# A relational graph-attention layer with 50,000 edges: nodes finished in seven pieces, a later last chain with its maxima in PSUM, and some reciprocal roots on GpSimd

**Profiler page.** One profiled execution on the slowest core, in us unless ns is written; L12 is line 12 of the kernel. 1 busy time (PEld: TensorE's weight loads), 2 busy tenths in 40 slices (PEclk: granted clock), 3 DMA queues, 4 the chain that ended last, 5 costly groups with the idle time before them and its releaser, 6 DMA issues.

```text
span 757.5 us, 13108 instructions
## 1 busy us (share of the span) xinstructions
PE 576.7 (76%) x2918; PEld 407.3 (54%) x2918; DVE 506.2 (67%) x1447; ACT 346.0 (46%) x1148; POOL 408.1 (54%) x425
## 2 busy tenths in 40 slices
PE   4999999999248776878878877877778877676540
PEld 4788888888025544555545545555555554444330
DVE  4542311111257888778989888979778988877877
ACT  2444444444304554454555465455365555445202
POOL 0100000000477777777777777777777777776434
PEclk9999999999657999999999999999999999999765
DMA  9555394444575677766667676677675677752004
GB/s 281 160 201 202 148 302 192 178 190 177 122 189 151 186 190 188 191 180 161 190 188 191 186 190 176 171 188 195 184 196 150 190 194 192 188 137 75 0 0 169
DMA packets 76871, 131.42 MB, mean 173 GB/s; under 512 B 44163, under 2 KB 52904, under 8 KB 73571
## 3 DMA queue, kind: packets, MB, share of 16 engines
q1 hardware_dynamic: 53860, 71.87, 29.7%
q0 software_dynamic: 19168, 55.52, 28.6%
q10 hardware_dynamic: 3766, 3.20, 1.3%
HBM read 97.44 MB, written 33.11 MB: 172 GB/s over the span
## 4 chain that ended last, share of the span: by engine, by line
POOL 31%; PE 26%; issue 24%; DVE 8%; DMA 8%; POOLq 2%; DVEq 1%; ACT 0%; SPq 0%; ACTq 0%
POOL G L464 31%; PE psH L531 19%; DMA G<-table,idx 6%; PE psH L666 3%; PE psE L521 2%; POOLq L460 2%; DVE M L1171 1%; DVE st L1217 1%; DMA Wnat<-in_W 1%; PE psH L501 1%; PE psX L510 1%; DMA sdst_d<-sdo 1%; DVE WTl L914 1%; DVE accW L1190 0%; PE psE L634 0%
## 5 line engine op out<-in xcount | busy, mean ns | idle before, releaser
L464 POOL DMA_INDIRECT G<-table,idx x392 | 376.5, 960 | 283.3 <-DMA sdst_d<-sdo 164.1
L666 PE MATMUL psH<-M,onehot 128*128 128x264 f32 x880 | 259.9, 426 | 76.9 <-DVE M L1171 75.2
L666 PEld LDWEIGHTS psH<-M,onehot 128*128 128x128 f32 x880 | 168.1, 206 | 127.7 <-issue 63.0
L754 ACT ACTIVATE apart<-iota_f,negslot 128x128 f32<-128x128 f32 x440 | 151.9, 393 | 9.2 <-DMA sdst_d<-sdo 5.6
L1171 DVE TENSOR_TENSOR M<-G,psH 128x528 f32<-128x528 f32 x220 | 150.9, 694 | 0.4 <-PE psH L657 0.4
L531 PE MATMUL psH<-WTh,xT 128*128 128x512 f32 x400 | 137.3, 405 | 0.0
L1190 DVE TENSOR_TENSOR accW<-psH,accW 128x264 f32 x220 | 94.5, 430 | 37.8 <-PE psH L666 28.7
L728 ACT COPY hbuf<-psH 128x512 f32<-128x512 f32 x100 | 58.8, 588 | 87.9 <-PE psH L531 87.9
L762 ACT ACTIVATE onehot<-apart 128x256 f32<-128x256 f32 x220 | 88.1, 400 | 3.4 <-PE psH L666 3.4
L531 PEld LDWEIGHTS psH<-WTh,xT 128*128 128x128 f32 x400 | 75.3, 188 | 16.2 <-issue 0.2
L794 ACT COPY ssx<-G 128x16 f32 x220 | 30.2, 204 | 108.8 <-POOLq L455 86.4
(11 more groups left out here) (161 smaller groups left out, 472.4 us busy)
## 6 DMA issues: line engine op xcount, KB each, us to landing
table<-hbuf SPq DMA_DIRECT2D x24, 1088.0 KB, 4.1
drow<-dst_d SPq DMA_DIRECT2D x22, 640.0 KB, 6.5
sdw<-sdst_d SPq DMA_DIRECT2D x220, 48.0 KB
typ<-typ_d SPq DMA_DIRECT2D x44, 160.0 KB, 5.8
G<-table,idx POOLq DMA_INDIRECT x392
msk<-mask_d SPq DMA_DIRECT2D x22, 160.0 KB
xres<-in_x ACTq DMA_DIRECT2D x6, 512.0 KB, 9.2
out<-xres SPq DMA_DIRECT2D x4, 640.0 KB
```

What stands on the lines that cost most here:

```text
L464: nc.gpsimd.indirect_dma_start(G[:, g % RING, t, :], None, table, bass.IndirectOffsetOnAxis(ap=idx[:, g, t:t + 1], axis=0)).then_inc(gath[ ...
L666: mm = nc.tensor.matmul(psP[s % 2][:, 0:ROW], onehot[:, s % HOTS, t, :], M[:, s % MSGS, t, :], start=t == 0, stop=t == T - 1)
L754: a_ = nc.scalar.activation(apart[:, s % 2, t, :], iota_f[:, :], ACT.Abs, bias=negslot[:, s, t:t + 1])
```

**Starting point.**

| what | value |
|---|---|
| median of three runs | 758.91 us (758.23 to 758.96) |
| the profiled execution, its own time | 759.13 us |
| its span in the trace | 757.5 us |
| VectorE, TensorE, GpSimd busy over the span | 506.2, 576.7, 408.1 us |
| last gather issued by GpSimd; last piece landed, first score copied | 691.42 us; 695.18 us |
| chain of the last batch on VectorE, first scan to `dif` | 697.04 to 711.78 us |
| last batch, its first message to its last merge | 713.23 to 736.24 us |
| after the last merge | 736.3 to 757.5 us: VectorE busy 15.71 us, TensorE 0 |
| statistics of five windows: `bn_stats`, `bn_aggr` | 1.72 us, 0.45 us |
| GpSimd: multiply, add of five windows | 2.35 us, 2.67 us |
| ScalarE, GpSimd, VectorE: scale and shift | ten windows 5.02, ten windows 7.69, five windows 1.70 us |
| granted TensorE clock 655 to 692.5, 697 to 713.2, 713.2 to 726.2, 726.2 to 736.3 us | 1.00, 0.62, 0.87, 0.67 |

**Task.**

```python
h_all = jnp.einsum('nf,rof->rno', x, W).reshape(8, 3125, 8, 32)   # x: 3125 x 256, 8 relations
h_src, h_dst = h_all[edge_type, src], h_all[edge_type, dst]       # 50,000 edges, sorted by dst
scores = einsum('ehd,hd->eh', h_src, attn_src) + einsum('ehd,hd->eh', h_dst, attn_dst)
scores = where(scores > 0, scores, 0.2 * scores)
amax = maximum(segment_max(scores, dst), 0.0)
w = exp(scores - amax[dst])
w = w / (segment_sum(w, dst) + 1e-12)[dst]
out = segment_sum(h_src * w[..., None], dst).reshape(3125, 256)
return layernorm(x + out)                                         # over 256, eps 1e-5
```

**Modification.** Windows are stored in seven transfers. The first 15 are finished in three blocks of five: GpSimd divides and adds window by window, takes `var + eps` to the power -0.5, and ScalarE scales them and SyncE stores them while the last batch is still summed. The last ten windows share one Newton chain on VectorE. In the last batch the chain of maxima stands two slots later, its four intermediate rows lie in PSUM, and `slopes`, `crossing` and `shifted` stand behind the loop. The statistics of one window stand in each slot of the last batch. `accW`'s denominator column starts at the epsilon, so that `inverse` is one operation.

```diff
-PARTS = [(0, 5), (5, 5), (10, 5), (15, 5), (20, 4), (24, 1)]
-EARLY = 4
+PARTS = [(0, 5), (5, 5), (10, 5), (15, 3), (18, 3), (21, 2), (23, 2)]
+FINAL = 15
+OUTS = [(0, 5), (5, 5), (10, 5)]
+BY_ACT, BY_POOL, BY_DVE = (15, 4), (19, 2), (21, 4)
+CHAIN, LATE = 6, 8
...
+        fwd_of = lambda b: fwd[:, :] if b < NB - 1 else psX[0][0:BH, 0:GE]
+        ml_of = lambda b: ml[:, :] if b < NB - 1 else psX[0][0:BH, GE:2 * GE]
+        mf_of = lambda b: mf[:, :] if b < NB - 1 else psX[1][0:BH, 0:GE]
+        mx_of = lambda b: mx[:, :] if b < NB - 1 else psX[1][0:BH, GE:2 * GE]
...
# SyncE
+            for w0, n in OUTS:
+                sp.wait_ge(o_act, w0 + n)
+                store_out(w0, n)
+            sp.wait_ge(o_dve, BY_DVE[1])
+            store_out(BY_DVE[0], BY_DVE[1] - 1)
+            for lo, hi in ((0, TAIL_SPRAY), (TAIL_SPRAY, TAIL)):
+                sp.dma_start(out[(WINDOWS - 1) * P + lo:(WINDOWS - 1) * P + hi, :], xres[lo:hi, WINDOWS - 1, :]).then_inc(o_st, 16)
+            sp.wait_ge(o_pool, BY_POOL[1])
+            store_out(*BY_POOL)
...
# GpSimd
+            def normalise(c):
+                w0, n = PARTS[c]
+                pool.wait_ge(rd_made, c + 1)
+                for w in range(w0, w0 + n):
+                    a = accW[:, w, :, 0:D]
+                    nc.gpsimd.tensor_tensor(a, a, rden[:, w, :].unsqueeze(2).to_broadcast([P, H, D]), ALU.mult).then_inc(y_made, 1)
+                for w in range(w0, w0 + n):
+                    pool.wait_ge(y_made, w + 1)
+                    x_ = xres[:, w, :].rearrange("p (h d) -> p h d", h=H)
+                    nc.gpsimd.tensor_tensor(x_, accW[:, w, :, 0:D], x_, ALU.add).then_inc(ysum_made, 1)
+            def roots(c):
+                w0, n = OUTS[c]
+                ws = slice(w0, w0 + n)
+                pool.wait_ge(mv_made, w0 + n)
+                nc.gpsimd.tensor_scalar(vare[:, ws], mv[:, ws, 1], 1.0, LN_EPS, ALU.mult, ALU.add).then_inc(var_made, 1)
+                nc.gpsimd.tensor_scalar(nmean[:, ws], mv[:, ws, 0], -1.0, 0.0, ALU.mult, ALU.add).then_inc(var_made, 1)
+                pool.wait_ge(var_made, 2 * c + 2)
+                nc.gpsimd.tensor_tensor(rstd[:, ws], vare[:, ws], neghalf[:, ws], ALU.pow).then_inc(pow_made, 1)
+                pool.wait_ge(pow_made, c + 1)
+                nc.gpsimd.tensor_tensor(shift[:, ws], nmean[:, ws], rstd[:, ws], ALU.mult).then_inc(dev_made, 1)
...
+            normalise(0)
+            normalise(1)
+            roots(0)
+            normalise(2)
+            normalise(3)
+            roots(1)
+            normalise(4)
+            normalise(5)
+            roots(2)
...
# TensorE
+                        first = CHAIN if b < NB - 1 else LATE
+                        if i == first - 1:
                             logits(b)
+                        if i == first + 1:
                             gather_ends(b)
+                        if i == first + 2:
                             spread_open(b)
                     if b >= 1:
                         if i == 0:
+                            if b == NB:
+                                spread_open(b - 1)
...
# ScalarE
+            for c, (w0, n) in enumerate(OUTS):
+                act.wait_ge(dev_made, c + 1)
+                finish(w0, n)
             act.wait_ge(shift_made, 1)
+            finish(*BY_ACT)
...
# VectorE
-                v.scalar_tensor_tensor(out=xl[:, :], in0=zc[:, :], scalar=NEG_SLOPE, in1=zc[:, :], op0=ALU.mult, op1=ALU.max).then_inc(xl_made, 1)
+                v.scalar_tensor_tensor(out=xl[:, :], in0=zc[:, :] if b < NB - 1 else zT, scalar=NEG_SLOPE, in1=zc[:, :], op0=ALU.mult, op1=ALU.max).then_inc(xl_made, 1)
...
-            inverted = {(NB - 1, 1): 0, (NB - 1, 6): 1, (NB, 1): 2, (NB, 6): 3}
-            measured = {(NB, 3): 0, (NB, 5): 1, (NB, 8): 2}
...
+            slopes(NB - 1)
+            crossing(NB - 1)
+            merge((NB - 1) * B - 1)
+            shifted(NB - 1)
+            inverse(2)
+            statistics(0, 5)
+            for i in range(B):
+                s = (NB - 1) * B + i
+                message(s)
+                if i:
+                    merge(s - 1)
+                if i in (3, 6, 8):
+                    inverse({3: 3, 6: 4, 8: 5}[i])
+                statistics(5 + i, 1)
             merge(STEPS - 1)
-            inverse(4)
-            inverse(5)
-            statistics(3)
-            deviations(0, 0, PARTS[EARLY][0])
-            divide(4)
-            divide(5)
-            statistics(4)
-            statistics(5)
-            deviations(1, PARTS[4][0], WINDOWS)
-            dve.wait_ge(shift_made, 2)
-            for w in range(PARTS[4][0], WINDOWS):
+            inverse(6)
+            statistics(15, 6)
+            divide(6)
+            statistics(21, 4)
+            deviations(FINAL, WINDOWS)
+            dve.wait_ge(shift_made, 1)
+            for w in range(BY_DVE[0], WINDOWS):
```

More of the change, by code:

```diff
@@ L211, in gnn_kernel @@
         vare = sb("vare", [P, WINDOWS])
+        nmean = sb("nmean", [P, FINAL])
+        neghalf = sb("neghalf", [P, FINAL])
         half = sb("half", [P, WINDOWS], I32)
@@ L265, in gnn_kernel @@
         mv_made, root_steps, shift_made, o_st = sem("mv_made"), sem("root_steps"), sem("shift_made"), sem("o_st")
+        neghalf_set, var_made, pow_made, dev_made = sem("neghalf_set"), sem("var_made"), sem("pow_made"), sem("dev_made")
+        last_y, last_ysum = sem("last_y"), sem("last_ysum")
         o_act, o_pool, o_dve = sem("o_act"), sem("o_pool"), sem("o_dve")
@@ L364, in _, with store_out @@
                     load_masks(b + 1)
[L366 to L373, removed]
+            def store_out(w0, n):
+                sp.dma_start(out[w0 * P:(w0 + n) * P, :].rearrange("(w p) f -> p w f", p=P), xres[:, w0:w0 + n, :]).then_inc(o_st, 16)
+            for w0, n in OUTS:
[7 more added lines that the diff above has]
+            store_out(*BY_POOL)
+            sp.wait_ge(o_st, 16 * (len(OUTS) + 5))
         @block.gpsimd
@@ L469, in _ @@
                 arrived(g)
-            for c in range(EARLY):
+            def normalise(c):
                 w0, n = PARTS[c]
[L474 to L481, removed]
+                pool.wait_ge(rd_made, c + 1)
[6 more added lines that the diff above has]
+                    nc.gpsimd.tensor_tensor(x_, accW[:, w, :, 0:D], x_, ALU.add).then_inc(ysum_made, 1)
@@ L482, in _ @@
+            nc.gpsimd.memset(neghalf[:, :], -0.5).then_inc(neghalf_set, 1)
+            pool.wait_ge(neghalf_set, 1)
+            normalise(0)
[7 more added lines that the diff above has]
+            roots(2)
             pool.wait_ge(shift_made, 1)
-            for w in range(PARTS[2][0], PARTS[EARLY][0]):
+            for w in range(BY_POOL[0], BY_POOL[0] + BY_POOL[1]):
@@ L679, in _ @@
                     if b < NB:
-                        if i == 5:
+                        first = CHAIN if b < NB - 1 else LATE
+                        if i == first - 1:
                             logits(b)
-                        if i == 7:
+                        if i == first + 1:
                             gather_ends(b)
-                        if i == 8:
+                        if i == first + 2:
                             spread_open(b)
@@ L827, in _, with finish @@
                             hot(s)
+            def finish(w0, n):
+                for w in range(w0, w0 + n):
+                    nc.scalar.activation(xres[:, w, :], xres[:, w, :], ACT.Identity, bias=shift[:, w:w + 1], scale=rstd[:, w:w + 1]).then_inc(o_act, 1)
+            for c, (w0, n) in enumerate(OUTS):
+                act.wait_ge(dev_made, c + 1)
+                finish(w0, n)
             act.wait_ge(shift_made, 1)
-            for w in range(PARTS[2][0]):
-                nc.scalar.activation(xres[:, w, :], xres[:, w, :], ACT.Identity, bias=shift[:, w:w + 1], scale=rstd[:, w:w + 1]).then_inc(o_act, 1)
+            finish(*BY_ACT)
+            w0, n = BY_ACT
+            act.wait_ge(o_act, w0 + n)
+            act.dma_start(out[w0 * P:(w0 + n) * P, :].rearrange("(w p) f -> p w f", p=P), xres[:, w0:w0 + n, :]).then_inc(o_st, 16)
         @block.vector
@@ L1106, in maxima @@
                 dve.wait_ge(z_mm, b + 1)
-                v.tensor_tensor_scan(fwd[:, :], mask(b, 0), zT, 0.0, ALU.mult, ALU.max).then_inc(fwd_made, 1)
+                v.tensor_tensor_scan(fwd_of(b), mask(b, 0), zT, 0.0, ALU.mult, ALU.max).then_inc(fwd_made, 1)
                 windows_of(b)
@@ L1112, in maxima @@
                 dve.wait_ge(fwd_made, b + 1)
-                v.tensor_tensor_scan(ml[:, ::-1], mask(b, 1)[:, ::-1], fwd[:, ::-1], 0.0, ALU.mult, ALU.max).then_inc(ml_made, 1)
+                v.tensor_tensor_scan(ml_of(b)[:, ::-1], mask(b, 1)[:, ::-1], fwd_of(b)[:, ::-1], 0.0, ALU.mult, ALU.max).then_inc(ml_made, 1)
                 slots_of(b)
@@ L1116, in maxima @@
                 v.tensor_tensor(abS[:, :, :], maskS[:, :].unsqueeze(2).to_broadcast([BH, B, 2]),
```

(79 more changed lines are left out.)

**Predicted.** The 62 us behind the last gather's landing were taken as one serial path through VectorE and TensorE. Four savings, 2.6, 5.3, 2 and 5.4 us, sum to 15.3 us off 758.9, so about 743.6 us; range 739 to 751.

**Effect.** Change in run time: -1.7%.

The kernel after takes 745.89 us (744.7 to 747.11) against 758.8 us for the kernel before: a ratio of 0.983 (0.981 to 0.985), or 12.9 us less. The profiled execution took 746.03 us, with a span of 744.3 us.

The account below looks back on a forecast made before the run.

Parts of the forecast that it names:

- filling the wait for the last gather: Before the last batch: two slots of the previous batch run while VectorE waits for the gather; about 2.6 us off.
- shorter waits of VectorE for GpSimd: In the last chain of maxima: three steps stop waiting for five-window GpSimd instructions; about 5.3 us off.
- a slightly shorter last batch: The last batch's ten slots, 23.0 us before, were taken to need 21 us; 2 us off.
- a shorter end: From the last merge to the end, 21.3 us before, was priced near 15.9 us; about 5.4 us off.
- the three steps that were long before: In the last chain: backward scan 2.80 us, ohB 1.80, rise 2.65; over 6 us of waiting for GpSimd.
- The other side: GpSimd falls behind the slots and VectorE waits over 15 us for its sums, about 760 us; slower had chance 0.03.

**Why the prediction was right, and where its terms were wrong.**

The kernel was forecast at 743.6 us (739 to 751) and measured at 745.9 us, from 758.8. The forecast priced four parts: filling the wait for the last gather, shorter waits of VectorE for GpSimd, a slightly shorter last batch, and a shorter end. All four were there and all the gain lay behind the last gather, as said: 62.3 us became 49.1 us, so 13.2 us against a forecast of 15.3. Nearly all of what is missing is in the end, whose stores were priced too low. That the parts ahead of it came out so close is in part luck, as two that were too high met gains that the forecast had not named.

**The main cause.** Nearly everything behind the last gather is one serial path, and it became shorter by 5.4 us before the last batch, 4.4 us in it and 3.4 us behind it. Three things on VectorE carry most of it. Between the last merge and the last shift it now has one Newton chain where it had two (3.7 us less), two windows to divide where it had five (2.1 us less) and cheaper inverses (0.5 us less): 8.65 us in place of 15.2. This is read from a stretch in which VectorE has no idle time for another engine, and no run undid it. 1.1 of the 3.7 us were waiting of the kind shown next: the first four steps of the old second Newton chain took 0.33 to 0.50 us each beside GpSimd's scaling, and the steps behind them 0.17 us. In the chain ahead of the last batch it waits 1.6 us for GpSimd where it waited 6.2. Two slots that now run in the wait for the last gather take another 1.9 us off it. The rest is 2.3 us in the last batch and 1.0 us of inverses and a wait for TensorE, and 3.1 us were given back behind the last shift. One block of statistics, 2.1 us, only went from the last batch to the time before it.

The wait for GpSimd is shown by experiment. With GpSimd's work on five windows in one instruction again and all else kept, the stretch before the last batch grew by 3.3 us and the kernel took 749.5 us. In that kernel VectorE's one-column subtraction took 2.65 us beside a GpSimd add of 2.65 us; it takes 0.14 us in the median. This is waiting, and it lasts as long as GpSimd's instruction. The Trainium skill, "SBUF — State Buffer", section "Who interferes with whom", says that a VectorE instruction with two SBUF inputs, or in a mode that uses two ports, and a GpSimd instruction that reads SBUF exclude each other, and that the one that starts second is blocked for the whole of the first. The traces agree: the merge, with one input in PSUM, took 0.43 us beside the same GpSimd work, and the backward scan, with its row in PSUM, took 0.67 us beside a GpSimd add of 2.67 us, where with its row in SBUF it took 2.80 us.

**Filling the wait for the last gather: predicted 2.6 us, measured 2.0.** With the chain of maxima put back two slots earlier, the idle time before its first scan was 4.1 us and not 1.6, and the first message of the last batch came 2.0 us later (kernel 747.6 us). A slot was priced merge to merge, at 1.32 us, and that held waits for TensorE; the two messages and two merges that left the chain are 1.9 us of VectorE's time.

**Shorter waits for GpSimd: predicted 5.3 us, about 4.6 by the steps' lengths.** The step that failed is that only the three steps that were long before can wait. These three, the backward scan, a one-hot comparison and the one-column subtraction, became 5.4 us shorter, as priced. But GpSimd's short pieces follow each other without a gap, so more steps meet one: the step before the subtraction went from 0.16 to 0.67 us and the one behind it from 0.22 to 0.55, together 0.8 us given back. Putting the five-window instructions back cost 3.3 us, with the scan still shielded by PSUM; putting the rows of maxima back in SBUF cost 0.5 us, with the pieces still short. The two cures overlap on the scan, since either alone frees it, so these two costs don't add up to what both are worth. Short pieces alone in the kernel before brought about 1.7 us by the timed runs (interval 0.4 to 3.0). The four rows in PSUM, which the forecast counted as the cure for the scan, matter little once the pieces are short: in SBUF the scan took 0.77 us.

Before the first message stands, besides, the block of statistics that was moved there, 2.1 us. Without it the stretch would be 7.5 us shorter, against 7.9 us forecast for the two parts. The 7.5 us are 1.9 and 4.6, 0.8 us of a wait for TensorE before the last merge of the stretch, which is gone, and 0.2 us of inverses. The last two were not in the forecast.

**The last batch: predicted 2 us, measured 4.4, of which 2.1 are the moved block.** The forecast counted this block within the same term, and by its own count the batch came to 18.6 + 2.1 = 20.7 us, where it had 21. What made the batch shorter adds up as follows. One block of statistics, 2.1 us, was moved ahead of the first message. The inverses cost about 1.0 us in place of 1.1. With the statistics still in blocks the waits for TensorE summed to 4.0 us against 5.25 before, 1.2 less. That makes 3.4 us, where the measured batch was 23.0 - 19.45 = 3.55 us shorter. The other 0.8 us are what the kernel after is ahead of the kernel with blocks. It is the most that the spreading of the statistics over the slots can have brought, since in that run the lower clock also lasted longer. The 1.2 us go along with TensorE's granted clock, which the stretches show (clock third from the end of the line); the kernel before:

```profile
726.00:730.00 4.00, 3.75 (x9) 2.79 (x10) 2.56 (x7) 0.00 (x0) 2.85 (x2) 0.53 0.00 0
...
733.00:736.30 3.30, 2.10 (x4) 1.17 (x4) 1.18 (x4) 0.00 (x0) 0.00 (x0) 0.52 0.00 0
```

and the kernel after:

```profile
716.00:720.00 4.00, 2.79 (x11) 1.86 (x12) 3.90 (x12) 0.00 (x0) 3.92 (x8) 1.00 0.47 164
```

Four matmuls of one slot took 2.10 us at 0.52, which is the lower level of 1.2 GHz, and take 1.13 us at 1.00, which is 2.4 GHz. Before, the last slot ran at the lower level, and VectorE waited 2.12 us for it; after, that wait is 0.60 us. What made the clock fall there was not isolated: the kernel with statistics in blocks, in which TensorE once stood idle for 1.9 us before a slot's matmuls, kept 1.00 from 716 us on.

**The end: predicted 5.4 us, measured 3.4. This is the term that missed.** The arithmetic was priced well: inverse, statistics, division and one Newton chain at 8.9 us, measured 8.65 from the last merge to the last shift. Scaling was priced at 1.4 to 2 us and took 2.1 to the first store's issue. The stores were priced at 5.2 us and took 7.05 from that issue to the end. From the last shift to the end of the span it is 9.2 us against 6.1 before, so 3.1 us of what the arithmetic saved were given back.

The number of bytes is not the main reason: behind the last shift 1.5 MB pass in the kernel after, and in the kernel before it were 1.3 MB, as the DMA was then still at work on windows scaled earlier; the kernel before, busy time by stretch, with share and rate of the DMA last:

```profile
752.00:754.00 2.00, 0.00 (x0) 0.00 (x0) 1.18 (x4) 0.00 (x0) 0.00 (x0) 0.50 0.90 308
754.00:755.00 1.00, 0.00 (x0) 0.00 (x0) 0.00 (x0) 0.00 (x0) 0.00 (x0) 0.50 0.94 349
```

The DMA worked from the last shift at 751.4 us to 755.6 us with hardly a gap, and the scaling of the last five windows was hidden behind it. After, it ends an early store at 736.0 us and has nothing to move until 737.9 us, while ten windows are scaled and their stores issued; then 1.2 MB pass by 741.7 us.

| from the last shift to the end, us | before | after |
|---|---|---|
| DMA at work | 4.2 | 0.9 + 3.8 |
| DMA idle between stores | 0 | 1.9 |
| last byte to the end of the span | 1.9 | 2.6 |

So 1.9 of the 3.1 us are DMA time that lies idle, because the arithmetic ahead of it became short. This is read from the traces and no run isolates it. The Trainium skill, "DMA: Bandwidth & Descriptors", section "Anatomy of one DMA — SWDGE (gpsimd) path", gives about 2.0 us for a transfer on the path that GpSimd issues, most of it the confirmation that the last byte was written. The stores here are issued by SyncE and ScalarE, and the traces show 2.6 us from the last byte to the end after, about 1.9 us before, and 1.0 us with the first stores held back, so it isn't one constant; what sets it stays open.

**The other side.** The danger named, GpSimd falling behind the slots by over 15 us, did not come: VectorE waited for TensorE alone in the last batch, and for GpSimd before no statistics. GpSimd's multiply and add took 1.23 us a window, a little over the 1.1 us of the forecast. The margin is thin at the end, though: GpSimd's sum of the 21st window ended at 725.6 us, 1.1 us before VectorE took its statistics, and its last sum at 728.0 us, 2.6 us before.

**What to carry to other kernels.**

Where VectorE has a chain of short steps beside GpSimd work, look for steps whose duration equals that of a GpSimd instruction. Cut GpSimd's instructions to the size of a wait that the chain can bear (here 3.3 us for a cut from 2.5 to 0.6 us each), and only then consider moving rows to PSUM; but count that short pieces without gaps touch more steps. When the arithmetic behind the last dependency is shortened, ask whether the DMA was still at work behind it: here a backlog of stores had hidden the last scaling, and when the backlog was gone, half of 6.55 us went back to scaling, issue and the time after the last byte.

**What the runs showed of the hardware that was not expected.**

- A cut GpSimd operation costs more in all: five multiplies of one window took 2.91 us where one of five windows takes 2.35 us, and five adds 3.24 us where one takes 2.67.
- The exclusion costs GpSimd too: the same five adds took 3.64 us when the maxima stood in SBUF.
- GpSimd's power with only five columns took 1.2 us, a multiply of five columns 0.2 us.

```profile
708.58 1.21 POOL L508 TENSOR_TENSOR rstd<-vare,neghalf 128x5 f32<-128x5 f32 x1
```

- Statistics of single windows cost 0.58 us each, in a block of five 0.42 us each, so filling a wait with them gives back two thirds of what it saves.
